# FFN weight loads and transposes moved from SyncE's queue to ScalarE's, the head reordered, convolution taps released tile by tile, a third quantised buffer

## The chip, the cores and the metric

The kernel runs on all 8 cores of one Trainium2 chip. Each core takes one sequence of 128 tokens by 512 features through the whole layer; the cores do not talk to each other. The metric is the device time of the slowest core in microseconds. The engines of a core are called by the profile's names: PE (TensorE), PEld (its weight loads), DVE (VectorE), ACT (ScalarE), POOL (GpSimd), SP (SyncE, which only issues DMAs). Each engine works through its own instructions in order; a wait on a semaphore holds everything behind it on that engine.

## What is computed

```python
x = x + mamba2(cond(x))            # L0_attn over L0_cond
x = x + ffn(cond2(x))              # L0_ffn over L0_cond2
# cond:   x @ W.T + 2 * low-rank of the top 2 of 8 experts (router with a language bias)
# mamba2: in_proj (512 -> 8192 gate, 8192 scan, 2*8*128 B and C, 128 dt), depthwise convolution of
#         4 taps and silu, one chunk of 128: M = (C B^T) * exp(segsum(A dt)), y = M X + D hs,
#         y * silu(gate), RMS norm over 8 groups of 1024, out_proj (8192 -> 512)
# cond2:  x @ W.T + 0.5 * low-rank of one of 5 adapters
# ffn:    RMS norm, x rounded to -127..127 per token, Wg, Wu (1376 x 512) and Wd (512 x 1376)
#         rounded to -127..127 per row, silu(gate) * up, rounded again, down, scaled back
```

## The kernel before

Everything is one hand-written program per engine, with semaphores between them.

**Head.** PE makes the router's logits, the product with the conditioning weight (`cwt`, in two halves), the low-rank part and `hT`, the features by tokens. From `hT` it makes dt; ACT, POOL and DVE turn dt into a softplus (`softplus_part` on DVE) and into `parts`, which POOL writes to memory and reads back as `rows`.

**The 16 quarters.** The 8192 scan and gate columns go in 16 steps, q = 0 to 15, of four 128-column tiles (QT = 4). In step q: PE transposes `hs` (`turn_hs`, L1021), projects the scan columns of step q+2 (`project_conv`, L982 into psH), spreads the decay sums of q+1 (`spread`, L1009), multiplies `LM` by `X` (`scan_product`, L1030), projects the gate of q+1 (`project_gate`, L982 into psG) and adds step q-1 to the output (`out_product`, L1058). DVE makes `X` (`times_dt`, L743), multiplies the decays by G (`decay_times_g`, L739), runs the convolution taps (`taps`, L716), the running sum of q+1 (`scan`, L731), then `skip_and_gate` (L749, L755), which leaves `xg` of step q. ACT does the base tap (`conv_in`, L504), the exponentials (`decay`, L528), silu of the convolution (`conv_act`, L516), and from `xg` the scaled copy `xn` (`normed`, L535), the squares (L541) and silu of the gate of q+1 (`gate_act`, L522). POOL adds squares.

**The FFN weights, in the same steps.** 15 units: 11 of gate and up rows (two tiles, 512 KB each), 4 of down rows (704 KB each). A unit u is loaded into one of three `raw` buffers (`load_raw`), DVE takes its greatest values and their inverses (`raw_scales`, L781 to L785), POOL scales and rounds it in place (`round_raw`, L442) and keeps it as bf16 in `q_raw` (`keep_raw`, L451), and a DMA transpose brings it into `guT` or `wdT` (`turn_raw`: two transposes for a unit of gate and up rows, one larger for a unit of down rows). `raw_scales(u)` waits for the load of u. On DVE `raw_scales(0)` stands after the taps of the third B/C tile, `raw_scales(1)` in step 0, and `raw_scales(q+2)` in step q right behind `skip_and_gate(q)`:

```python
skip_and_gate(q)
if q == NQ - 3:
    taps(NBC + NQ - 1)
if q + 1 < NQ and unit_of(q + 1) is not None:
    raw_scales(unit_of(q + 1))          # unit_of(q) = q + 1 below N_UNITS = 15
```

`keep_raw(u)` waits until the transposes that read its `q_raw` buffer before have landed; `load_raw(u)` waits until unit u-3 is kept.

**SP's queue.** SP issues all weight loads: `wq` (the projections, six slots, 1 MB each, reused when PE has projected), `wo` (the output projection, four slots, 1 MB), the raw units and their transposes, interleaved by one written order per step (`load_raw(q+2)`, `turn_raw(q-2)`, two `load_w`, one `load_wo`).

**Tail.** After step 15: adapter product, FFN norm, rounding, gate and up, down. It starts with the transposes all landed.

Of the kernel before, what the change touches and what calls it, by code (L numbers as in the profile page):

```python
# [53 lines left out]
EARLY = NQ - N_LATE  # L54
WARM_NORM, WARM_ROUND = 12, 16
W_SLOTS = 6
WO_SLOTS = 4
RAW_SLOTS = 3

# [20 lines left out]
def build(nc, x_tok, x_t, lang_id, label_id, cond_wt, cond_rt, cond_at, cond_bt, in_wdt, in_w, conv_w, conv_b,  # L80
          dt_bias, a_log, d_col, norm_col, out_w, cond2_wt, lora_at, lora_bt, rms_w, w_gate_up, w_down, out):
    ctx = ExitStack()
    with ctx:
# [49 lines left out]

        idi = sb("idi", [1, 1], I32)
# [7 lines left out]
        gexp = sb("gexp", [P, NE, RC], F32)  # L142
        lows = sb("lows", [P, SEQ], F32)
        Hg = sb("Hg", [P, SEQ], F32)
# [4 lines left out]
        sp, xa = (sb("t_" + n, [P, SEQ], F32) for n in "sp xa".split())  # L149
        parts = sb("parts", [P, PARTS, SEQ], BF16)  # L150
# [7 lines left out]
        LM = [sb(f"LM{i}", [P, QH, SEQ], F32) for i in range(2)]  # L158
# [12 lines left out]
        q_raw = [sb(f"q_raw{i}", [P, FP], BF16) for i in range(2)]  # L171
# [56 lines left out]
        consts, dve_consts = sem("consts"), sem("dve_consts")  # L228
# [16 lines left out]
        turned = [sem(f"turned{i}") for i in range(2)]  # L245
# [25 lines left out]
        def turns_before(u):  # L271

            return 16 * sum(turns_of(v) for v in range(u % 2, u, 2))
# [5 lines left out]
        def _(sy):  # L279
# [12 lines left out]
            def load_raw(u):  # L292

                need(sy, raw_kept, u - RAW_SLOTS + 1)
                to, at = raw[u % RAW_SLOTS], raw_loaded[u % RAW_SLOTS]
                if u < N_GU:
                    sy.dma_start(to[:, 0:GU_UNIT * DM].rearrange("p (i d) -> p i d", i=GU_UNIT), w_gate_up[u]).then_inc(at, 16)
                else:
                    sy.dma_start(to[:], w_down[u - N_GU]).then_inc(at, 16)

            def turn_raw(u):

                sy.wait_ge(raw_kept, u + 1)
                if u < N_GU:
                    for i in range(GU_UNIT):
                        n = GU_UNIT * u + i
                        sy.dma_start_transpose(guT[:, :, n * P:(n + 1) * P], q_raw[u % 2][:, i * DM:(i + 1) * DM]  # L307
                                               ).then_inc(turned[u % 2], 16)
                else:
                    sy.dma_start_transpose(wdT[:, :, (u - N_GU) * P:(u - N_GU + 1) * P], q_raw[u % 2][:]  # L310
                                           ).then_inc(turned[u % 2], 16)

# [7 lines left out]
            for i in range(W_SLOTS):  # L320
# [4 lines left out]
                if i == 3:  # L325
                    load_raw(0)
# [5 lines left out]
            load_raw(1)  # L332
# [18 lines left out]
            turn_raw(N_UNITS - 1)  # L351
# [19 lines left out]
        def _(pool):  # L371
# [73 lines left out]
            def keep_raw(u):  # L445

                pool.wait_ge(raw_round, u + 1)

                need(pool, turned[u % 2], turns_before(u))
                n = GU_UNIT * DM if u < N_GU else FP  # L450
                nc.gpsimd.tensor_scalar(q_raw[u % 2][:, 0:n], raw[u % RAW_SLOTS][:, 0:n], 1.0, -ROUND, ALU.mult, ALU.add).then_inc(raw_kept, 1)  # L451
# [43 lines left out]
        def _(act):  # L495
            A = nc.scalar.activation

            def conv_in(c, done):
# [61 lines left out]

            act.wait_ge(hpar_kept, 1)
# [12 lines left out]
            act.wait_ge(conv_loaded, CONV_LOADS)  # L574
            conv_in(0, bc_index(0) + 1)
# [10 lines left out]
            for q in range(NQ):  # L586
# [13 lines left out]
                if q + 1 < NQ:  # L600
                    gate_act(q + 1)
# [654 lines left out]
```

## Time and profile before

| | us |
|---|---|
| median of 3 runs (lowest, highest) | 279.29 (278.55, 302.84) |
| the profiled execution: its own time | 278.12 |
| its span on the slowest core (all cores: 274.7 to 276.4) | 276.4 |
| PE / PEld busy | 260.7 / 206.5 |
| DVE / ACT / POOL busy | 212.7 / 132.3 / 83.2 |

The span runs from the first to the last instruction of the program on one core. Granted TensorE clock is 0.998 to 1.000 on all cores. An engine's busy time is the union of its instructions; what a DMA takes is told by its issue (on the queue of an engine, marked q) and its time to landing. A timeline row is: start, duration, engine, source line, operation, what it writes and reads, shape, count, and in brackets the idle time of the engine just ahead and what ended it.

### The profile page before, as it was taken

The numbers are of one execution on the slowest core, as the hardware profiler recorded it, in microseconds if no ns is written. First come the engines' busy times: TensorE is split into PE (matmuls) and PEld (weight loads), VectorE is DVE, ScalarE is ACT, GpSimd is POOL, SyncE is SP. The second block draws the span as 40 slices with busy tenths as digits, with TensorE's granted clock in tenths as the row PEclk, the third lists the DMA queues.
The fourth block names the chain that finished last, engine by engine and source line by source line (L and its number), as shares of the span: only waits on it lengthen the run. The fifth ranks groups of instructions, "written<-read, shape, count | busy, mean of one in ns | idle before, by whom it ended". The sixth has DMA issues, their size and how long they took to land.

```text
span 276.4 us, 5019 instructions; the slowest of 8 cores (274.7 to 276.4 us)
## 1 busy us (share of the span) xinstructions
PE 260.7 (94%) x1859; PEld 206.5 (75%) x1859; DVE 212.7 (77%) x534; ACT 132.3 (48%) x274; POOL 83.2 (30%) x126
## 2 busy tenths in 40 slices
PE   3799799999999997999999999999999999999995
PEld 3789798998787876787877878787878777546444
DVE  2313799999699769786997899699969998633494
ACT  1017445785636265436645473626265456522220
POOL 1006140034060505133850605061543712200140
PEclk9999999999999999999999999999999999999999
DMA  7999999999999999999999999999999990403401
GB/s 139 364 329 334 344 325 347 335 336 301 134 272 318 338 291 359 306 337 327 313 338 281 357 289 372 247 394 244 399 327 307 344 241 31 152 2 92 157 0 42
DMA packets 30376, 74.37 MB, mean 269 GB/s; under 512 B 19715, under 2 KB 20143, under 8 KB 23439
## 3 DMA queue, kind: packets, MB, share of 16 engines
q1 hardware_dynamic: 30055, 73.82, 89.2%
q8 instruction: 15, 0.25, 0.4%
q0 software_dynamic: 144, 0.20, 0.2%
q14 instruction: 10, 0.08, 0.1%
q10 hardware_dynamic: 152, 0.02, 0.0%
HBM read 69.33 MB, written 0.37 MB: 252 GB/s over the span
## 4 chain that ended last, share of the span: by engine, by line
PE 63%; DMA 16%; DVE 10%; ACT 3%; POOL 3%; SPq 2%; issue 1%; POOLq 0%; DVEq 0%; ACTq 0%
PE psG L982 15%; PE psH L982 14%; PE psO L1058 14%; DMA guT<-q_raw 13%; DVE cv L716 5%; PE psY L1030 4%; DMA cwt<-cond_wt 3%; PE psH L1058 3%; PE psS L1009 2%; PE psT L1021 2%; POOL q_raw L451 2%; SPq L307 2%; PE psH L959 1%; ACT cv L504 1%; PE psH L1194 1%
## 5 line engine op out<-in xcount | busy, mean ns | idle before, releaser
L982 PE MATMUL psH<-hT,wq 128*128 128x128 f32 x640 | 74.9, 275 | 2.2 <-DVE cv L716 2.2
L982 PEld LDWEIGHTS psH<-hT,wq 128*128 128x128 f32 x640 | 72.9, 192 | 2.8 <-DVE cv L716 2.8
L716 DVE SCALAR_TENSOR_TENSOR cv<-psH,cw,cv 128x127 f32<-128x127 f32 (+2 forms) x240 | 63.1, 337 | 4.6 <-ACT cv L504 3.7
L982 PE MATMUL psG<-hT,wq 128*128 128x128 f32 x512 | 61.3, 278 | 0.0
L982 PEld LDWEIGHTS psG<-hT,wq 128*128 128x128 f32 x512 | 58.4, 192 | 2.2 <-issue 2.2
L504 ACT ACTIVATE cv<-psH,cb,cw 128x128 f32<-128x128 f32 x80 | 30.1, 456 | 51.3 <-PE psH L982 51.3
L1058 PE MATMUL psO<-wo,xn 128*128 128x512 f32 x112 | 50.6, 593 | 0.0
L451 POOL TENSOR_SCALAR q_raw<-raw 128x1024 bf16<-128x1024 f32 (+1 forms) x15 | 17.5, 1166 | 94.8 <-DMA guT<-q_raw 89.4
L731 DVE TENSOR_TENSOR_SCAN LM<-psS,keep_gt 128x512 f32<-128x512 f32 x32 | 37.2, 1202 | 0.0
L1058 PEld LDWEIGHTS psO<-wo,xn 128*128 128x128 f32 x112 | 20.1, 190 | 19.8 <-issue 16.2
L535 ACT ACTIVATE xn<-xg,ncol 128x128 f32<-128x128 f32 x64 | 20.4, 389 | 29.2 <-DVE xg L755 29.2
L528 ACT ACTIVATE LM<-LM 128x512 f32<-128x512 f32 x32 | 19.2, 626 | 16.6 <-DVE LM L731 16.5
L739 DVE TENSOR_TENSOR LM<-LM,G 128x512 f32<-128x512 f32 x32 | 25.3, 832 | 2.3 <-ACT LM L528 2.3
L442 POOL TENSOR_SCALAR raw<-raw,finv 128x512 f32<-128x512 f32 (+1 forms) x26 | 21.2, 824 | 16.6 <-DVE finv L785 16.6
L743 DVE TENSOR_TENSOR X<-psT,dts 128x512 f32<-128x512 f32 x16 | 11.0, 689 | 15.0 <-PE psT L1021 15.0
L781 DVE TENSOR_REDUCE fmax<-raw 128x2 f32<-128x1024 f32 (+1 forms) x15 | 19.7, 1317 | 0.0
L1030 PEld LDWEIGHTS psY<-LM,X 128*64 128x64 f32 x256 | 13.6, 136 | 6.8 <-issue 5.9
L749 DVE SCALAR_TENSOR_TENSOR y<-hs,dcol,psY 128x128 f32<-128x128 f32 x64 | 17.5, 334 | 1.2 <-PE psY L1030 1.2
L1030 PE MATMUL psY<-LM,X 128*64 128x128 f32 x256 | 17.5, 279 | 0.0
L388 POOL TENSOR_TENSOR sq<-sq 128x256 f32<-128x256 f32 x15 | 13.5, 899 | 13.3 <-ACT sq L541 13.3
L516 ACT ACTIVATE hs<-cv 128x512 f32<-128x512 f32 x20 | 12.7, 634 | 2.1 <-DVE cv L716 1.9
L1021 PEld LDWEIGHTS psT<-ident,hs 128*128 128x128 f32 x64 | 7.9, 141 | 7.2 <-issue 7.1
(216 smaller groups left out, 246.1 us busy)
## 6 DMA issues: line engine op xcount, KB each, us to landing
wq<-in_w SPq DMA_DIRECT2D x36, 1024.0 KB, 10.8
wo<-out_w SPq DMA_DIRECT2D x16, 1024.0 KB, 13.5
raw<-w_gate_up SPq DMA_DIRECT2D x11, 512.0 KB, 11.8
raw<-w_down SPq DMA_DIRECT2D x4, 704.0 KB, 9.8
gu_s<-ws_dram SPq DMA_DIRECT2D x1, 1408.0 KB, 7.9
cwt<-cond_wt SPq DMA_DIRECT2D x2, 512.0 KB, 7.5
c2wt<-cond_wt SPq DMA_DIRECT2D x1, 1024.0 KB, 5.7
guT<-q_raw SPq DMA_TRANSPOSE x22, 10.4
```

The lines of the kernel that those rows point to most:

```text
L442: last = nc.gpsimd.tensor_scalar(part, part, finv[:, u % RAW_SLOTS, i:i + 1], ROUND, ALU.mult, ALU.add)
L451: nc.gpsimd.tensor_scalar(q_raw[u % 2][:, 0:n], raw[u % RAW_SLOTS][:, 0:n], 1.0, -ROUND, ALU.mult, ALU.add).then_inc(raw_kept, 1)
L504: last = A(cv[c % 2][:, i, :], psH[c % 2][:, i * P:(i + 1) * P], ACT.Identity, bias=cb[:, n:n + 1], scale=cw[:, n, PAD:PAD + 1])
L528: A(part, part, ACT.Exp).then_inc(exp_done, 1)
L535: A(xn[q % 2][:, i, :], xg[q % 2][:, i, :], ACT.Copy, scale=ncol[:, QT * q + i:QT * q + i + 1]).then_inc(xn_done, 1)
L716: V.scalar_tensor_tensor(cv[c % 2][:, i, back_:SEQ], psH[c % 2][:, i * P:i * P + SEQ - back_], cw[:, QT * c + i, k:k + 1], cv[c % 2][:, i, ...
L731: V.tensor_tensor_scan(LM[q % 2][:, half * QH // 2:(half + 1) * QH // 2, :].rearrange("p h t -> p (h t)"), psS[half][:], keep_gt[:].rearra ...
L739: V.tensor_tensor(LM[q % 2][:, heads, :], LM[q % 2][:, heads, :], G[:, heads, :], ALU.mult).then_inc(m_done, 1)
L781: V.tensor_reduce(fmax[:, 0:n], data, AX.X, ALU.max, apply_absolute_value=True).then_inc(raw_stats, 1)
L982: last = M(ps[:, t * P:(t + 1) * P], wq[i % W_SLOTS][:, k, t * P:(t + 1) * P], hT[:, k, :], start=k == 0, stop=k == KT - 1)
L1030: last = M(psY[HP * (h % 2):HP * (h % 2 + 1), h // 2 * P:(h // 2 + 1) * P], X[q % 2][:, h, :], LM[q % 2][:, h, :], start=True, stop=True)
L1058: last = M(out_bank(q)[:], xn[q % 2][:, i, :], wo[q % WO_SLOTS][:, i, :], start=q % 2 == 0 and i == 0, stop=q % 2 == 1 and i == QT - 1)
```

## The change

`load_raw` and `turn_raw` are now functions of ACT's program, and what they issue goes out on ACT's queue. SP keeps `wq`, `wo` and the small loads. On ACT, `load_raw(0)` stands behind the first `conv_in`, `load_raw(1)` behind the `conv_in` of the first scan tiles, and in step q `turn_raw(q)` and then `load_raw(q+2)` stand behind `gate_act(q+1)`. There are three `q_raw` buffers instead of two. `raw_scales` on DVE and `round_raw`, `keep_raw` on POOL stand where they stood.

Further: the base tap signals DVE after each 128-column tile instead of after four (`conv_base`, one count a tile; `taps` still waits for all four of its tile group); ACT's softplus steps, the dt product on PE and `softplus_part` on DVE go behind the first projection; the transpose of dt and DVE's copy of it go later; PE multiplies a constant tile 20 times before the logits and 18 times behind them (`keep_awake`); the head's products change places; `sum_squares` goes behind `project_gate`. `LM` shares its memory with buffers of the head.

```diff
@@ sync: gone, with all calls @@
-            def load_raw(u):
-                need(sy, raw_kept, u - RAW_SLOTS + 1)
...
-            def turn_raw(u):
-                sy.wait_ge(raw_kept, u + 1)
...
             for q in range(NQ):
-                if q < N_UNITS - 2:
-                    load_raw(q + 2)
-                if q >= 2:
-                    turn_raw(q - 2)
                 if 2 * q + 9 < NBC + 2 * NQ:
                     load_w(2 * q + 9)
@@ scalar @@
+            def load_raw(u):
+
+                need(act, raw_kept, u - RAW_SLOTS + 1)
+                to, at = raw[u % RAW_SLOTS], raw_loaded[u % RAW_SLOTS]
+                if u < N_GU:
+                    act.dma_start(to[:, 0:GU_UNIT * DM].rearrange("p (i d) -> p i d", i=GU_UNIT), w_gate_up[u]).then_inc(at, 16)
+                else:
+                    act.dma_start(to[:], w_down[u - N_GU]).then_inc(at, 16)
+
+            def turn_raw(u):
+
+                act.wait_ge(raw_kept, u + 1)
+                if u < N_GU:
+                    for i in range(GU_UNIT):
+                        n = GU_UNIT * u + i
+                        act.dma_start_transpose(guT[:, :, n * P:(n + 1) * P], q_raw[u % TURN_SLOTS][:, i * DM:(i + 1) * DM]
+                                               ).then_inc(turned[u % TURN_SLOTS], 16)
...
                 for i in range(QT):
                     n = QT * c + i
-                    last = A(cv[c % 2][:, i, :], psH[c % 2][:, i * P:(i + 1) * P], ACT.Identity,
-                             bias=cb[:, n:n + 1], scale=cw[:, n, PAD:PAD + 1])
-                last.then_inc(conv_base, 1)
+                    A(cv[c % 2][:, i, :], psH[c % 2][:, i * P:(i + 1) * P], ACT.Identity,
+                      bias=cb[:, n:n + 1], scale=cw[:, n, PAD:PAD + 1]).then_inc(conv_base, 1)
...
+            conv_in(0, bc_index(0) + 1)
+            load_raw(0)
             act.wait_ge(hpar_kept, 1)
             act.wait_ge(dt_done, 1)
...
             conv_in(NBC, hs_index(0) + 1)
+            load_raw(1)
...
                 if q + 1 < NQ:
                     gate_act(q + 1)
+                if q < N_UNITS:
+                    turn_raw(q)
+                if q + 2 < N_UNITS:
+                    load_raw(q + 2)
                 if q == NQ - 3:
@@ gpsimd @@
-                need(pool, turned[u % 2], turns_before(u))
+                need(pool, turned[u % TURN_SLOTS], turns_before(u))
@@ vector @@
-                dve.wait_ge(conv_base, c + 1)
+                dve.wait_ge(conv_base, QT * (c + 1))
@@ tensor @@
+            pe.wait_ge(warm_ready, 1)
+            keep_awake(WARM_START)
             pe.wait_ge(x_loaded, 16)
...
+            keep_awake(WARM_LOAD)
...
-                if q >= 2 and q % 2 == 0:
+                if q == NQ - 2:
                     sum_squares(q // 2 - 1)
...
                 if q < NQ - 2:
                     project_gate(q + 1)
+                if 2 <= q < NQ - 2 and q % 2 == 0:
+                    sum_squares(q // 2 - 1)
```

ACT's instructions in steps 1 and 2 before (names as in the program; the numbers behind them tell buffers apart; line numbers are those of the kernel before):

```order
L535 ACTIVATE xn_77<-xg_133,ncol 128x128 x4
L541 ACTIVATE sq<-xg_133 128x512
L522 ACTIVATE gate_129<-psG 128x512
L528 ACT_TABLE_LOAD
L528 ACTIVATE LM_125<-LM_125 128x512 x2
L504 ACTIVATE cv_120<-psH,cb,cw 128x128 x4
```

The same place in the changed program (its line numbers and its buffer numbers are its own):

```order
L530 ACTIVATE xn_77<-xg_134,ncol 128x128 x4
L536 ACTIVATE sq<-xg_134 128x512
L517 ACTIVATE gate_130<-psG 128x512
L488 DMA_TRANSPOSE guT<-q_raw_143 128x4x128 x2
L478 DMA raw_78<-w_gate_up 128x1024
L523 ACT_TABLE_LOAD
L523 ACTIVATE LM_81<-LM_81 128x512 x2
L500 ACTIVATE cv_123<-psH,cb,cw 128x128 x4
```

Two transposes of unit 1 and the load of unit 3 (its buffer is raw_78) stand between the gate of step 2 and the exponentials of step 2. On DVE the rows around `raw_scales` in step 1 read alike in both programs; here they are from the kernel before, with the same unit 3 in raw_78:

```order
L731 SCALAR_TENSOR_TENSOR LM_125<-psS,keep_gt 128x512 x2
L749 SCALAR_TENSOR_TENSOR y_131<-hs_123,dcol,psY 128x128 x4
L755 TENSOR_TENSOR xg_133<-y_131,gate_130 128x512
L781 TENSOR_REDUCE fmax<-raw_78 128x2
L783 TENSOR_SCALAR ws<-fmax 128x2
L785 RECIPROCAL finv<-ws 128x2
L743 TENSOR_TENSOR X_127<-psT,dts 128x512
L739 TENSOR_TENSOR LM_125<-LM_125,G 128x512 x2
```

Nothing moved on DVE here: the read of unit 3 is the next instruction behind the one that writes `xg`, and `xg` is what ACT's row `xn` reads.

SP's queue before, in its steps 1 and 2 (raw units, transposes, projection weights `wq`, output weights `wo`):

```order
L297 DMA raw_78<-w_gate_up 128x1024
L285 DMA wq_71<-in_w 128x2048
L285 DMA wq_66<-in_w 128x2048
L290 DMA wo_74<-out_w 128x2048
L347 DMA acc<-x_tok 128x512
L297 DMA raw_79<-w_gate_up 128x1024
L307 DMA_TRANSPOSE guT<-q_raw_141 128x4x128 x2
L285 DMA wq_67<-in_w 128x2048
```

and the same place in the changed program:

```order
L289 DMA wq_71<-in_w 128x2048
L289 DMA wq_66<-in_w 128x2048
L294 DMA wo_74<-out_w 128x2048
L323 DMA acc<-x_tok 128x512
L289 DMA wq_67<-in_w 128x2048
```

The raw loads and the transposes are gone from it; the rest keeps its order.

## Rows read from the trace of the kernel before

**Rows 1.** The page: busy time of each engine; the chain's share by engine.

```profile
PE 260.7 (94%) x1859; PEld 206.5 (75%) x1859; DVE 212.7 (77%) x534; ACT 132.3 (48%) x274; POOL 83.2 (30%) x126
PE 63%; DMA 16%; DVE 10%; ACT 3%; POOL 3%; SPq 2%; issue 1%; POOLq 0%; DVEq 0%; ACTq 0%
```

**Rows 2.** Waits of PE between 55 and 135 us: waiter, releaser: total, times, longest.

```profile
PE psT L1036 <- POOL sqsum L395: 1.9, 2, 1.5
```

**Rows 3.** Timeline of SP: start, duration, issue (unit 6, then transposes of unit 2).

```profile
91.15 0.35 SPq L297 DMA_DIRECT2D raw<-w_gate_up  x1
91.54 6.55 SPq L307 DMA_TRANSPOSE guT<-q_raw  x2
```

**Rows 4.** Timeline of DVE through steps 3, 4 and 5.

```profile
97.06 0.69 DVE L755 TENSOR_TENSOR xg<-y,gate 128x512 f32<-128x512 f32 x1
97.67 1.21 DVE L781 TENSOR_REDUCE fmax<-raw 128x2 f32<-128x1024 f32 x1
...
100.03 0.69 DVE L743 TENSOR_TENSOR X<-psT,dts 128x512 f32<-128x512 f32 x1 [0.75 <-PE psT L1021]
102.04 1.29 DVE L739 TENSOR_TENSOR LM<-LM,G 128x512 f32<-128x512 f32 x2 [1.31 <-ACT LM L528]
...
109.70 0.69 DVE L755 TENSOR_TENSOR xg<-y,gate 128x512 f32<-128x512 f32 x1
110.31 1.21 DVE L781 TENSOR_REDUCE fmax<-raw 128x2 f32<-128x1024 f32 x1
...
114.57 0.69 DVE L743 TENSOR_TENSOR X<-psT,dts 128x512 f32<-128x512 f32 x1 [1.39 <-PE psT L1021]
...
118.99 0.75 DVE L773 SCALAR_TENSOR_TENSOR acc<-psO,r_col,acc 128x512 f32<-128x512 f32 x1 [0.66 <-POOL r_col L401]
...
123.03 0.69 DVE L755 TENSOR_TENSOR xg<-y,gate 128x512 f32<-128x512 f32 x1
```

**Rows 5.** Timeline of ACT behind `xg` of steps 3 and 4.

```profile
97.78 1.28 ACT L535 ACTIVATE xn<-xg,ncol 128x128 f32<-128x128 f32 x4 [4.93 <-DVE xg L755]
...
99.49 0.57 ACT L522 ACTIVATE gate<-psG 128x512 f32<-128x512 f32 x1
...
112.85 0.57 ACT L522 ACTIVATE gate<-psG 128x512 f32<-128x512 f32 x1
```

**Rows 6.** By tile, `guT`, `wdT`, `raw`: count, ns min/median/max, first and last start.

```profile
L307 SPq DMA_TRANSPOSE guT<-q_raw x22: 1179/2155/8312, 59.3 to 195.5; - x22
L310 SPq DMA_TRANSPOSE wdT<-q_raw x4: 4158/4752/9850, 200.2 to 222.1; - x4
L781 DVE TENSOR_REDUCE fmax<-raw x15: 1203/1210/1614, 37.9 to 214.2; 128x2 f32<-128x1024 f32 x11, 128x1 f32<-128x1408 f32 x4
DMA to landing us min/median/max: 9.1/11.2/18.5
```

**Rows 7.** DMA issues: count, KB each, median us from issue to landing.

```profile
c2wt<-cond_wt SPq DMA_DIRECT2D x1, 1024.0 KB, 5.7
xT<-x_t SPq DMA_DIRECT2D x1, 256.0 KB, 2.8
rows<-seg_rows POOLq DMA_DIRECT2D x3, 32.0 KB, 6.5
```

**Rows 8.** Timeline of DVE: `xg` of step 0 and of step 13.

```profile
59.56 0.69 DVE L755 TENSOR_TENSOR xg<-y,gate 128x512 f32<-128x512 f32 x1
225.36 0.69 DVE L755 TENSOR_TENSOR xg<-y,gate 128x512 f32<-128x512 f32 x1
```

**Rows 9.** The chain in order of time: start, us, what.

```profile
10.40 0.85 PE psG L959 x4
20.71 0.37 ACT t_au L563
106.98 3.68 PE psG L982 x32
```

**Rows 10.** Timeline of PE: the first `spread`.

```profile
46.85 0.60 PE L1009 MATMUL psS<-rows,pick 48*128 48x512 bf16 x2
```

**Rows 11.** Timeline of ACT: the last gate, and `xn` of step 15.

```profile
241.12 0.60 ACT L522 ACTIVATE gate<-psG 128x512 f32<-128x512 f32 x1
242.53 1.28 ACT L535 ACTIVATE xn<-xg,ncol 128x128 f32<-128x128 f32 x4 [0.82 <-DVE xg L755]
```

**Rows 12.** Windows: busy by engine, granted clock, DMA share, GB/s.

```profile
106.00:119.00 13.00, 12.41 (x88) 9.90 (x90) 10.84 (x29) 6.20 (x13) 4.62 (x9) 1.00 1.07 321
```

More of the change, by code:

```diff
@@ L58 @@
 RAW_SLOTS = 3
+TURN_SLOTS = 3
 def bc_index(j):
@@ L132, in build @@
         in_tail, in_late = [in_wq[0], in_wq[0] + 4 * slot], [in_wq[0] + 4 * slot, in_wq[1]]
+        LM, in_LM = region_of(lambda: [sb(f"LM{i}", [P, QH, SEQ], F32) for i in range(2)])
         idi = sb("idi", [1, 1], I32)
@@ L169, in build @@
         acc = sb("acc", [P, DM], F32)
-        q_raw = [sb(f"q_raw{i}", [P, FP], BF16) for i in range(2)]
+        q_raw = [sb(f"q_raw{i}", [P, FP], BF16) for i in range(TURN_SLOTS)]
         fmax = sb("fmax", [P, GU_UNIT], F32)
@@ L244, in build @@
         raw_stats, raw_round, raw_kept = sem("raw_stats"), sem("raw_round"), sem("raw_kept")
-        turned = [sem(f"turned{i}") for i in range(2)]
+        turned = [sem(f"turned{i}") for i in range(TURN_SLOTS)]
         wsT_ready, wsT_kept = sem("wsT_ready"), sem("wsT_kept")
@@ L271, in turns_before @@
         def turns_before(u):
-            return 16 * sum(turns_of(v) for v in range(u % 2, u, 2))
+            return 16 * sum(turns_of(v) for v in range(u % TURN_SLOTS, u, TURN_SLOTS))
         block = ctx.enter_context(nc.Block())
@@ L946, in _, with keep_awake @@
             turn = nc.tensor.transpose
+            def keep_awake(products):
+                for _ in range(products):
+                    M(psO[:, 0:2 * P], warm[:, 0:P], warm[:], start=True, stop=True)
+            pe.wait_ge(warm_ready, 1)
+            keep_awake(WARM_START)
             pe.wait_ge(x_loaded, 16)
@@ L969, in _ @@
             last.then_inc(low_done, 1)
+            dense(1, range(1, 2))
             pe.wait_ge(gexp_done, 1)
@@ L972, in _ @@
             turn(psT[:, 0:SEQ], gexp[:].rearrange("p e r -> p (e r)"), ident[:]).then_inc(gt_done, 1)
+            dense(1, range(2, KT))
             pe.wait_ge(hg_done, 1)
@@ L1061, in out_product @@
                     last.then_inc(o_ready, 1)
-            pe.wait_ge(wdt_loaded, 16)
             for k in range(KT):
                 pe.wait_ge(h_kept[k % 2], k // 2 + 1)
-                last = M(psO[:, 0:SEQ], wdt[:, k, :], hT[:, k, :], start=k == 0, stop=k == KT - 1)
-            last.then_inc(dt_done, 1)
             for j in range(NBC):
                 project_conv(j, bc_index(j))
-                if j == 1:
+                if j == 0:
+                    pe.wait_ge(wdt_loaded, 16)
+                    for k in range(KT):
+                        last = M(psO[:, 0:SEQ], wdt[:, k, :], hT[:, k, :], start=k == 0, stop=k == KT - 1)
+                    last.then_inc(dt_done, 1)
+                if j >= 2:
+                    gram(j - 2)
+                if j == 2:
                     pe.wait_ge(dt_pool, DT_SP)
                     turn(psO[:, P:2 * P], sp[:], ident[:]).then_inc(dtT_done, 1)
-                if j >= 2:
-                    gram(j - 2)
             project_conv(NBC, hs_index(0))
@@ L1156, in _ @@
             low_rank(1)
-            for i in range(2):
-                pe.wait_ge(turned[i], turns_before(N_UNITS + (N_UNITS + i) % 2))
+            for i in range(TURN_SLOTS):
+                pe.wait_ge(turned[i], 16 * sum(turns_of(v) for v in range(i, N_UNITS, TURN_SLOTS)))
             keep_clock(psH[0], WARM_NORM)
```

67 lines of the change are left out of this document (27 added, 40 removed).

## Prediction

> **What bounds the kernel now.** I read the page first: PE is busy for 260.7 of 276.4 us and holds 63% of the chain that ended last [rows 1]. Then PE's waits: between 55 and 135 us it waited 1.9 us in all, both times for POOL's sum of squares [rows 2]. So from about 55 to 240 us PE sets the pace. From `xg` of step 0 to `xg` of step 13 (starts 59.56 and 225.36) is 165.8 us for 13 steps, 12.75 us a step [rows 8]. The reader should see three more things before costing the edit.
>
> DVE has little to spare. From the read of unit 5 (97.67) to the end of `xg` of step 4 (109.70 + 0.69 = 110.39) is 12.72 us, of which it was idle for 0.75 and 1.31: 10.66 us of work. From the read of unit 6 (110.31) to the end of `xg` of step 5 (123.72) is 13.41, less 1.39 and 0.66: 11.36 [rows 4]. The mean is 11.0 us of DVE's own work a step, so about 1.75 us of 12.75 is slack.
>
> The raw loads have a long lead. SP issued unit 6 at 91.15 [rows 3]; DVE read it at 110.31 [rows 4], 19 us later. The median raw load takes 11.2 us to land, the fastest 9.1 [rows 6]. The lead hides all of it.
>
> Where DVE reads. In step q the instruction behind `xg` of q is the read of unit q+2: `xg` ends at 97.75 and the read starts at 97.67 in the trace, back to back [rows 4]. ACT's `xn` of step q waits for that same `xg` (4.93 us idle, released by it at 97.78) [rows 5].
>
> **The change: raw loads.** On ACT the load of unit q+2 now stands in step q behind `xn`, the squares, the gate of q+1 and the transposes of unit q. `xn` of q needs `xg` of q. DVE, which has just made `xg` of q, wants unit q+2 at once. So the load cannot be issued before DVE is already waiting for it, and everything behind `raw_scales` on DVE (the decays times G, `X`, the taps, the running sum, the next `xg`) waits too; PE's `scan_product` waits for those, and `xg` of q+1 starts ACT's next round. The lead of 19 us becomes a closed loop, once a step, for q = 0 to 12. Its length:
>
> - ACT from the end of `xg` to the end of the gate: 99.49 + 0.57 - 97.75 = 2.31 us in step 3, 112.85 + 0.57 - 110.39 = 3.03 in step 4 [rows 4, 5]. Mean 2.7.
> - Issuing two transposes. No ACT queue issued one before; on SP one takes 1.18 us at least, 2.16 in the median and 8.31 at most [rows 6]. Both values above the least were taken in a queue full of other loads; ACT's queue is empty when it comes to them, since its last raw load is a step old. I take two at 1.18, 2.4 us.
> - From issue to landing of 512 KB. Below: 2.8 us, the 256 KB of `xT` as the first DMA of all [rows 7]. Above: 9.1 us, the fastest raw load in the crowded queue [rows 6]. The 1 MB of `c2wt` in a quiet queue took 5.7 [rows 7], which puts 512 KB between, at some 3.8; two transposes go ahead of it in the same queue, 0.26 MB or about 1.2 us at a rate somewhat below the 321 GB/s of the busy stretch [rows 12]. I take 5.0, nearer to the quiet end because a slower step asks less of the DMA engines: 3.7 MB a step in 21 us instead of 12.75.
> - DVE's own work: 11.0.
>
> The loop is 11.0 + 2.7 + 2.4 + 5.0 = 21.1 us a step. In steps 9 and 10 it loads down rows: 704 KB, 0.6 us more at 321 GB/s, and the read takes 1.61 instead of 1.21 us [rows 6], so 22.1. In steps 11 and 12 the one transpose of a down unit takes 4.16 instead of two at 1.18 [rows 6], so 23.9. Nine steps at 21.1, two at 22.1 and two at 23.9 make 281.9 us, 116.1 more than the 165.8 of now.
>
> The Trainium skill (DMA: Bandwidth & Descriptors, Issuing engines are not separate DMA queues) states that DMAs issued by SP and ACT run on the same 16 DMA engines and interleave, and that issuing from more engines only saves the sequencer's issue time. By that the raw load would land as in the crowded queue, 9.1 us, and the loop would be 25.2 us and the time some 450; by the quiet rows it is the 5.0 above. The trace shows the issue time that SP would save, 6.55 us for two transposes in rows 3, and no step here waits for SP.
>
> **The rest of the change.** Behind it:
>
> - Head. Dense products of 0.425 us each at 10.40 (0.85 for two) against 0.23 once PE is under way (3.68 for 16) [rows 9]; `keep_awake` and the new order may give back some 4 us there. But the first `spread` at 46.85 [rows 10] also needs `rows`, which come from dt by way of ACT, POOL and two DMA trips (6.5 us the second [rows 7]). ACT's first dt step, at 20.71 now [rows 9], goes behind the first `conv_in` and a load, so it starts no earlier, and `rows` do not either. I give the head and the taps by tile 1 us together (bounds: 3 gained, 2 lost if `rows` come late).
> - `sum_squares` behind the gate: the 1.9 us of PE's waits [rows 2] are inside steps that DVE now paces. Nothing. Without that cover it would gain 1.9.
> - Third `q_raw` buffer: POOL stops waiting for transposes, but POOL is not on the loop. Nothing.
> - Tail. Units 13 and 14 are transposed by ACT in steps 13 and 14: 4.2 us each ahead of the last exponentials and between the gate at 241.12 and `xn` of step 15 at 242.53 [rows 11], which PE's last output products need. Part of it lies beside PE's work; I charge 4 us in all (bounds 2 and 8).
>
> **Sum.** 276.4 + 116.1 - 1 + 4 = 395.5 us of span, plus the 1.7 us that the profiled execution lay above its span (278.12 against 276.4): 397.2, say 397 us. That execution is 1.2 us under the median of the runs, 279.29, which is within what a measurement of this kernel can tell from no change, about 2%.
>
> Lowest by these rows: a landing of 2.8 us makes the loop 18.9 and the 13 steps 253.3 us; with 3 gained in the head and a tail of 2, 365 us. Highest: a landing of 9.1 makes the loop 25.2, the 13 steps 335.2 and the time 450.
>
> **Rivals.**
>
> - *The load lands fast.* 2.8 us as for the first DMA: 365 us. For it: the queues run dry inside a 21 us step. Against it: two transposes in front of it and twice the bytes. Chance 0.07.
> - *PE slows too.* PE would be idle for about 8 of 21 us. In the rows it gave a product every 0.425 us after a mostly idle start and every 0.23 later [rows 9], at a granted clock of 1.00 (2.4 GHz) in the busy stretch [rows 12]. If every step ran at the slow rate, PE's 12.75 us would be 24 and outlast the loop by 2.9: 397 + 13 x 2.9 = 435 us. Against it: only products of the head showed that rate. Chance 0.10.
> - *The transposes hold up the load.* If DMA engines take one small transpose packet for each large weight packet, the two transposes and the raw load behind them finish only once SP's loads of the step have; a landing of 10 us makes the loop 26.1 and the time 397 + 13 x 5 = 462 us. For it: DMA is fully booked now (share 1.07 in [rows 12]). Against it: three 1 MB loads a step leave half of 21 us free. Chance 0.09. The Trainium skill (DMA: Bandwidth & Descriptors, Queues, rings and completion order) states that an engine takes turns between its queues packet by packet; no run so far has transposes and weights in two queues.
> - *The wait is hidden: not slower.* DVE's slack is 1.75 us a step; if ACT's part and the landing together stay under that, the loop does not bind and the kernel gains the 1.9 of [rows 2] and the 1 of the head, some 275 us. It decides at 1.75 us between `xg` and the landing, where the least by rows is 2.31 + 2.36 + 2.8 = 7.5. Only an error in my reading of the order could bring it. Chance 0.03.
>
> The forecast, the closed loop near 21 us, has 0.71 (its own range 373 to 425, a landing between 3.5 and 7). The range of 364 to 440 takes in the fast landing and the slow PE and leaves out the held-up transposes and the hidden wait, 0.12. Slower by over 2%: 0.97; within 2%: 0.02; faster by over 2%: 0.01.
>
> **What would show it.** Right: DVE idle some 10 us a step ahead of the read of `raw`, released by the raw load, for 13 of 15 units; `xg` 21 us apart until step 13; POOL no longer waiting for transposes; the chain made of raw loads and DVE, not of PE. Wrong step by step: two transposes issued by ACT in more than 2.4 us; a raw landing away from 5.0; projections slower than 0.23 us a product; steps 13 to 15 not 4 us longer. Wrong altogether: DVE finds unit q+2 landed when it has made `xg` of q.

## The result, and the profile after

The changed kernel takes 429.36 us (median of 6 runs, 420.53 to 441.69) against 279.89 of the kernel before. The forecast was 397 us, with a range of 364 to 440. Some executions of a kernel come out longer than its others, often with a lower granted clock on one die: without them (420.53, 421.98 and 423.14 us are left of this kernel) the change is 1.51 times as long, 95% interval 1.503 to 1.516, and the profiled execution, 435.58 us, is one of the longer ones.

Its span is 434.1 us on core 6 (the cores lie between 406.2 and 434.1); its rows below are from core 6, and where the cores differ their range stands beside it. Its page, busy times, then the chain by engine, then the chain by line:

```profile
PE 313.8 (72%) x1895; PEld 246.8 (57%) x1897; DVE 213.5 (49%) x535; ACT 132.4 (30%) x274; POOL 87.0 (20%) x126
...
PE 33%; DMA 28%; DVE 22%; ACT 6%; ACTq 4%; issue 4%; POOL 1%; POOLq 0%
DMA raw<-w_gate_up 19%; PE psH L996 9%; DMA raw<-w_down 6%; PE psG L996 6%; DVE cv L718 6%; DVE LM L733 5%; DVE fmax L783 4%; ACTq L488 4%; DVE LM L741 3%; PE psO L1072 2%; PE psH L1072 2%; ACT xn L530 2%; PE psO L953 2%; DMA rows<-seg_rows 2%; PE psT L1035 2%
```

DVE did the same work as before (213.5 us against 212.7 [rows 1]) in a span 158 us longer. On the chain, where PE had 63% [rows 1], it has 33%; raw loads (19% and 6%), DVE and ACT have the most of the rest. The waits of core 6: waiter, releaser, us in total, times, longest.

```profile
DVE fmax L783 <- DMA raw<-w_gate_up: 115.6, 9, 17.8
...
PE psT L1035 <- DVE r_col L770: 51.9, 7, 10.6
PE psY L1044 <- DVE LM L741: 42.2, 8, 12.0
DVE fmax L783 <- DMA raw<-w_down: 37.5, 4, 11.9
...
DVE LM L733 <- PE psS L1023: 12.2, 8, 3.3
```

DVE waits for a raw unit 13 times, 153.1 us in all. The 158 us that the span grew by are nearly this one number (on the eight cores DVE waits 135.8 to 155.8 us for raw). PE waits for DVE in turn. One step in DVE's rows (start, us, engine and line, what; in brackets the idle time ahead and what ended it):

```profile
156.18 1.22 DVE L783 TENSOR_REDUCE fmax<-raw 128x2 f32<-128x1024 f32 x1 [12.99 <-DMA raw<-w_gate_up]
...
166.11 0.69 DVE L757 TENSOR_TENSOR xg<-y,gate 128x512 f32<-128x512 f32 x1
177.01 1.22 DVE L783 TENSOR_REDUCE fmax<-raw 128x2 f32<-128x1024 f32 x1 [10.22 <-DMA raw<-w_gate_up]
...
185.88 2.34 DVE L733 TENSOR_TENSOR_SCAN LM<-psS,keep_gt 128x512 f32<-128x512 f32 x2 [1.50 <-PE psS L1023]
```

and in ACT's and its queue's, between that `xg` and the read of the next unit:

```profile
167.03 0.63 ACT L511 ACTIVATE hs<-cv 128x512 f32<-128x512 f32 x1
167.13 1.21 ACTq L488 DMA_TRANSPOSE guT<-q_raw  x1
167.57 0.97 ACT L530 ACTIVATE xn<-xg,ncol 128x128 f32<-128x128 f32 x3
168.38 1.33 ACTq L488 DMA_TRANSPOSE guT<-q_raw  x1
...
169.25 0.57 ACT L517 ACTIVATE gate<-psG 128x512 f32<-128x512 f32 x1
169.74 0.72 ACTq L478 DMA_DIRECT2D raw<-w_gate_up  x1
```

`xg` ends at 166.80, the load goes out at 169.74, lands at 176.99, and DVE reads at 177.01. This is the predicted loop, round by round. The rows also show that ACT's queue issued the first transpose at 167.13, while the engine was still at the instruction ahead of `xn`, and the second at 168.38, while it was at `xn`: issue and computation overlap, which the sum had added up.

From the end of `xg` of step 0 (67.02) to that of step 13 (375.61) are 308.6 us, 23.7 a step, where it was 12.75 [rows 8]. On the eight cores it is 22.5 to 23.9 a step.

### The profile page after: what moved, and what is told of

It is laid out like the page before. It is cut to its first block, busy times and chain, and to the rows that moved or that the text cites. A ratio compares the mean times of both kernels' runs of the same rounds, so it can differ in the third digit from the quotient of the medians.

```text
span 434.1 us, 5094 instructions; the slowest of 8 cores (406.2 to 434.1 us)
## 1 busy us (share of the span) xinstructions
PE 313.8 (72%) x1895; PEld 246.8 (57%) x1897; DVE 213.5 (49%) x535; ACT 132.4 (30%) x274; POOL 87.0 (20%) x126
## 4 chain that ended last, share of the span: by engine, by line
PE 33%; DMA 28%; DVE 22%; ACT 6%; ACTq 4%; issue 4%; POOL 1%; POOLq 0%
DMA raw<-w_gate_up 19%; PE psH L996 9%; DMA raw<-w_down 6%; PE psG L996 6%; DVE cv L718 6%; DVE LM L733 5%; DVE fmax L783 4%; ACTq L488 4%; DVE LM L741 3%; PE psO L1072 2%; PE psH L1072 2%; ACT xn L530 2%; PE psO L953 2%; DMA rows<-seg_rows 2%; PE psT L1035 2%
## 5 line engine op out<-in xcount | busy, mean ns | idle before, releaser
L783 DVE TENSOR_REDUCE fmax<-raw 128x2 f32<-128x1024 f32 (+1 forms) x15 | 19.9, 1325 | 153.1 <-DMA raw<-w_gate_up 115.6
L996 PE MATMUL psH<-hT,wq 128*128 128x128 f32 x640 | 87.1, 302 | 2.2 <-DVE cv L718 1.7
L996 PEld LDWEIGHTS psH<-hT,wq 128*128 128x128 f32 x640 | 85.6, 219 | 3.0 <-DVE cv L718 2.3
L996 PE MATMUL psG<-hT,wq 128*128 128x128 f32 x512 | 75.3, 317 | 0.0
L996 PEld LDWEIGHTS psG<-hT,wq 128*128 128x128 f32 x512 | 72.1, 229 | 4.8 <-issue 4.8
L1044 PE MATMUL psY<-LM,X 128*64 128x128 f32 x256 | 24.4, 347 | 57.1 <-DVE LM L741 42.2
L1044 PEld LDWEIGHTS psY<-LM,X 128*64 128x64 f32 x256 | 18.9, 175 | 65.5 <-DVE X L745 54.3
L1072 PE MATMUL psO<-wo,xn 128*128 128x512 f32 x112 | 56.0, 645 | 0.0
L1035 PE MATMUL psT<-ident,hs 128*128 128x128 f32 x64 | 12.9, 339 | 51.9 <-DVE r_col L770 51.9
L417 POOL TENSOR_SCALAR raw<-raw,finv 128x512 f32<-128x512 f32 (+1 forms) x26 | 25.7, 999 | 93.0 <-DVE finv L787 92.9
L733 DVE TENSOR_TENSOR_SCAN LM<-psS,keep_gt 128x512 f32<-128x512 f32 x32 | 37.3, 1206 | 12.2 <-PE psS L1023 12.2
L523 ACT ACTIVATE LM<-LM 128x512 f32<-128x512 f32 x32 | 19.3, 626 | 73.8 <-DVE LM L733 73.7
L376 POOL TENSOR_TENSOR r_col<-r_col 128x1 f32<-128x1 f32 x8 | 6.7, 839 | 66.3 <-DVE r_col L770 66.3
```

Source lines behind the costliest of these rows:

```text
L417: last = nc.gpsimd.tensor_scalar(part, part, finv[:, u % RAW_SLOTS, i:i + 1], ROUND, ALU.mult, ALU.add)
L523: A(part, part, ACT.Exp).then_inc(exp_done, 1)
L733: V.tensor_tensor_scan(LM[q % 2][:, half * QH // 2:(half + 1) * QH // 2, :].rearrange("p h t -> p (h t)"), psS[half][:], keep_gt[:].rearra ...
L783: V.tensor_reduce(fmax[:, 0:n], data, AX.X, ALU.max, apply_absolute_value=True).then_inc(raw_stats, 1)
L996: last = M(ps[:, t * P:(t + 1) * P], wq[i % W_SLOTS][:, k, t * P:(t + 1) * P], hT[:, k, :], start=k == 0, stop=k == KT - 1)
L1035: last = turn(psT[:, i * P:(i + 1) * P], hs[(NBC + q) % 2][:, i, :], ident[:])
```

## The experiments

Twelve kernels ran, in three sets of four; the kernels of a set share a chip and its runs of the kernel before.

### The move alone, and the rest alone

`e5_only_move` is the kernel before with only this edit (cut: the two functions, the loads of units 0 and 1 and the last transpose move with it to the places of the change):

```diff
@@ sync @@
-                if q < N_UNITS - 2:
-                    load_raw(q + 2)
-                if q >= 2:
-                    turn_raw(q - 2)
@@ scalar, behind gate_act(q + 1) @@
+                if q < N_UNITS:
+                    turn_raw(q)
+                if q + 2 < N_UNITS:
+                    load_raw(q + 2)
```

`e2_rest_only` is the changed kernel with the opposite edit: loads and transposes back on SP, all else as changed.

> The kernel before with one part of the change: loads and transposes of the raw units on ACT's queue at the places of the change; two quantised buffers, old head, old taps. The closed loop: xg about 23 us apart until step 13, 405 to 420 us, the changed kernel less the head's 7 us. If the loss needs the third buffer, the head or the moved sum of squares too: under 350 us.

> The changed kernel with loads and transposes of the raw units back in SP's queue, in the order of the kernel before; head, taps by tile, third buffer and sum of squares stay changed. The closed loop: 280 to 288 us, slower than before by the head alone (xg of step 0 was 6.8 us later in the trace of the change), less the 1.9 us of waits for the sum of squares. A loss that sits in the head or in the taps: over 350 us.

Measured beside a kernel before of 278.48 us: the move alone 425.54 and 430.06 us (median of all four runs 431.58), the rest alone 280.32. The move alone was expected at 405 to 420; its head is shorter, as expected (`xg` of step 0 at 60.88 us on its slowest core, 67.02 in the change), but its 13 steps are not (311.4 us, 308.6 in the change). DVE's waits for raw with the move alone:

```profile
DVE fmax L779 <- DMA raw<-w_gate_up: 117.9, 9, 23.6
...
DVE fmax L779 <- DMA raw<-w_down: 36.5, 4, 10.3
```

154.4 us, as in the whole change. The move is the cause: alone it costs as much as the whole change. The rest costs 1.8 us, less than 1%, by one execution of each kernel.

### Opening the loop by a unit of lead

`e1_lead` is the changed kernel with each load a unit earlier:

```diff
             conv_in(NBC + 1, hs_index(1) + 1)
+            load_raw(2)
...
-                if q + 2 < N_UNITS:
-                    load_raw(q + 2)
+                if q + 3 < N_UNITS:
+                    load_raw(q + 3)
```

> The changed kernel with every raw unit loaded one step earlier: unit 2 ahead of the steps, and unit q+3 instead of q+2 in step q, at the same place on ACT, behind the same two transposes. The closed loop (DVE waits in step q for a load that ACT can only issue after xg of q): the loop is gone, DVE's idle time ahead of the reads of raw falls from 153 us to under 20, xg is about 13 us apart and the time falls to 280 to 295 us, the head's 7 us of loss staying. ACT's transposes as the cause: they are issued as before, so more than half of the 140 us of loss stays, over 350 us. PE's clock as the cause: it stays under 0.9 in the steps and the time over 350 us.

Measured: 337.74 us (329.04 to 346.98), between the two expectations. DVE's 153 us of waiting shrank to 35.0, so the loop was what made it; but even 329 is far above the 280 to 295 expected if the loop were all. ACT shows what stands there instead:

```profile
74.01 0.60 ACT L517 ACTIVATE gate<-psG 128x512 f32<-128x512 f32 x1
74.02 17.09 ACTq L488 DMA_TRANSPOSE guT<-q_raw  x2
91.15 0.58 ACTq L478 DMA_DIRECT2D raw<-w_gate_up  x1
91.76 1.28 ACT L523 ACT_TABLE_LOAD   x1 [17.15 <-issue]
```

Issuing two transposes took 17.09 us, and all of ACT stood behind it for 17.15. That is a second cost, which the closed loop had hidden.

### Loads and transposes apart

In `e3_loads_back` the loads return to SP's queue and the transposes stay on ACT; in `e4_turns_back` the other way round. `e6_load_first` keeps both on ACT and swaps their order, `e10_lead_first` does that with the lead of `e1_lead`:

```diff
@@ e3_loads_back, scalar; load_raw as before in sync @@
                 if q < N_UNITS:
                     turn_raw(q)
-                if q + 2 < N_UNITS:
-                    load_raw(q + 2)
@@ e4_turns_back, scalar; turn_raw as before in sync @@
-                if q < N_UNITS:
-                    turn_raw(q)
                 if q + 2 < N_UNITS:
                     load_raw(q + 2)
@@ e6_load_first (e10_lead_first: with q + 3, and load_raw(2) ahead of the steps) @@
-                if q < N_UNITS:
-                    turn_raw(q)
                 if q + 2 < N_UNITS:
                     load_raw(q + 2)
+                if q < N_UNITS:
+                    turn_raw(q)
```

> The raw loads go back to SP's queue, to their places in the kernel before (the load of unit q+2 first in step q); the transposes stay on ACT behind the gate of the next step. If the closed loop through the loads is the whole cause, the loads are early again, DVE waits at most a few us for raw and the time is 280 to 292. If the transposes on ACT's queue cost by themselves (in the run with the loads a unit ahead, two of them landed 17 to 27 us after their issue and held ACT's issue for 6.6 and 10.4 us), POOL waits for turned transposes, ACT's exponentials of a step come late, and the time is above 300.

> The transposes go back to SP's queue, to their places in the kernel before; the loads stay on ACT behind the gate. The loop xg, ACT, load, DVE stays closed in any theory. If the transposes issued just ahead are what makes a gate/up unit land 9 us behind its issue where 5.0 was forecast, the landing falls to about 6, the way through ACT is shorter by what the issue of the transposes still takes there, and a step takes 19 to 20.5 us where it took 23.7: 375 to 392. If the projection weights of SP's queue set the landing, it stays about 9 and the time is 405 to 425.

> In step q the load of unit q+2 is issued ahead of the transposes of unit q, both still on ACT behind the gate. The loop stays closed. If the transposes ahead of the load set its landing, it falls from 9 to 5 or 6 us and the time is 375 to 395; if the traffic of SP's queue sets it, it stays about 9, only the issue of the transposes leaves the loop, and the time is 405 to 425.

> As the run with the loads a unit ahead (337.74), but in step q the load of unit q+3 is issued ahead of the transposes of unit q. If the stall of that run (26.9 us of DVE for one unit, landed 33 us after its issue) came from transposes that stood ahead of the load on the same queue, the stall is gone or below 10 us and the time is 283 to 305. If the load itself starves beside the projection weights of SP's queue, the stall stays above 20 us and the time is above 320.

On the chip of this set the kernel before took 303.15 to 304.63 us, in every execution with at least two cores at a granted clock of 0.90 and spans of 299.8 to 302.9. Its other cores, at 0.98 or above, have spans of 275.3 to 283.3. A time of the four kernels divided by 304 thus shows less than what the edit costs; they are read by the spans and steps of their eight cores, against these cores and the 164 to 166 us that the 13 steps take in the trace of the kernel before.

**Transposes alone on ACT (e3):** 331.65 us (320.39 to 344.37). The "above 300" of the second theory decides nothing here, since the kernel before is above 300 on this chip too; the cores do. At clocks of 0.93 to 0.96 their spans are 301.6 to 320.3, and the 13 steps take 188.6 to 209.1 us, 24 to 45 more than before. DVE waits for no raw unit. Waits of its slowest core:

```profile
POOL q_raw L440 <- DMA guT<-q_raw: 75.9, 7, 16.8
ACT L537 <- issue: 45.8, 6, 15.7
DVE LM L751 <- ACT LM L537: 40.4, 6, 12.7
```

A transpose landed 20.3 us after its issue in the median (16.6 to 22.5 on the eight cores). ACT stood for 45.8 us ahead of the exponentials while its queue issued, and DVE waited 40.4 for them. The queues on the same page (q1 is SP's, q10 ACT's: packets, MB, share of 16 engines):

```profile
q1 hardware_dynamic: 12327, 69.50, 69.5%
q10 hardware_dynamic: 17880, 4.35, 19.4%
```

A packet of ACT's transposes is 243 bytes (4.35 MB in 17,880), one of SP's loads 5.6 KB (69.50 in 12,327). The Trainium skill (DMA: Bandwidth & Descriptors, Queues, rings and completion order) states that a DMA engine takes turns between queues packet by packet; landing times of 20 us for 128 KB agree with such turns, though no run here shows single turns.

**Loads alone on ACT (e4):** 375.3 us, 1.237 times the 304 (interval 1.226 to 1.248), just inside the 375 to 392 expected of a shorter loop. On the slowest core `xg` of step 0 ends at 63.61 and of step 13 at 322.40, 19.9 us a step (18.6 to 19.9 on the eight). The load now goes out some 0.9 us behind `xg` (3.6 in the change), with no transpose ahead of it, and a gate and up unit lands after 6.7 us in the mean of units 3 to 10 (8.6 in the change; on the eight cores 5.8 to 7.2 and 6.1 to 8.6). DVE still waits 77.8 and 24.4 us for raw. The spans of 357.6 to 373.0 and the 13 steps of 242 to 259 us are some 75 to 95 us above those of the kernel before. So the closed loop alone costs that much and is the larger of the two causes.

**Load ahead of the transposes (e6):** 382.88 us, 1.245 times the 304 (1.224 to 1.266). The load goes out 0.1 to 0.9 us behind `xg`, but lands as late as before: 9.3 us in the mean of units 3 to 10 on the slowest core, 6.8 to 9.3 on the eight. The transposes of the step, ahead of the load in the change, were not what made the landing slow. In the mean of the eight cores it is 7.2 us in the change, 7.5 here and 6.4 in e4: transposes on the same queue count for about 1 us, their place ahead of the load for nothing. The landing followed the second theory, the time the range of the first: I had expected only a small gain from the shorter way through ACT, and it was worth 3.0 us a step (20.7 from 23.7).

**Lead, load first (e10):** 344.51 us, the spans of its cores 313.0 to 344.3, and not for the reason expected of a time above 320. The load is early (DVE waits for raw 16.3 us in all), but ACT stands behind the issue of transposes for 60.6 us at the exponentials and 24.1 at `conv_in`:

```profile
74.55 0.35 ACTq L478 DMA_DIRECT2D raw<-w_gate_up  x1
74.94 20.04 ACTq L488 DMA_TRANSPOSE guT<-q_raw  x2
95.02 1.28 ACT L523 ACT_TABLE_LOAD   x1 [19.88 <-issue]
```

### Both cures together

`e14_lead_turns_back` has the lead of e1 and the transposes on SP as in e4.

> The loads stay on ACT but a unit ahead (unit 2 before the steps, unit q+3 in step q); the transposes go back to SP's queue. If the change costs by exactly two things, the loop through the loads (opened here by the lead) and the transposes that hold ACT's issue (gone here), DVE waits less than 10 us for raw in all, no issue of ACT takes over 1 us, and the time is within 3% of the kernel before beside it, as that of the change without the move was (ratio 0.99 to 1.03). If the 13 loads on ACT cost by themselves, or starve beside SP's weights, the ratio is 1.06 or more.

Measured: 286.38 us beside a kernel before of 279.58, 1.024 times (one execution each, so without an interval). No issue of a load on ACT took over 0.36 us. What is left of DVE's waits:

```profile
DVE fmax L797 <- DMA raw<-w_gate_up: 6.7, 1, 6.7
...
DVE fmax L797 <- DMA raw<-w_down: 3.9, 1, 3.9
```

10.6 us, just over the 10 expected. So the 150 us are two things: the loop through the loads, and ACT held by the issue of transposes. The lead alone leaves 51 us over the kernel before (329.04 against 278.48, one execution each), the transposes moved back alone 75 to 95 by the cores of e4, both leave 7. On SP's queue the transposes also take long (13.9 us for one issue at most), but there only SP stands behind them.

### Does PE's clock set the time?

`e7_fill` puts 40 constant products in front of `scan_product` in steps 1 to 13:

```diff
                 pe.wait_ge(x_done, q + 1)
                 need(pe, y2_done, QT * q)
+                if 0 < q < NQ - 2:
+                    for _ in range(FILL):
+                        M(psY[:, 0:2 * P], warm[:, 0:P], warm[:], start=True, stop=True)
```

> The changed kernel with 40 constant products of 256 columns on PE ahead of each scan product of steps 1 to 13, written to psY, which the scan product then overwrites; they give PE work where it waits for DVE. The closed loop: the granted clock rises from 0.80 towards 1.0, products come every 0.23 us, but xg stays 20 to 24 us apart and the time stays within 25 us of the changed kernel's 422. PE's clock as the cause: with the clock up the time falls to under 340 us.

Measured: 469.36 us. The fill stood behind PE's wait for `X`, where DVE waits for PE next, and so lengthened the loop itself:

```profile
L1044 PE MATMUL psY<-warm 128*128 128x256 bf16 x520 | 71.2, 307 | 43.2 <-DVE X L746 43.2
```

71.2 us of fill, 40 us more time where at most 25 were expected, and a mean clock of 0.80 to 0.86 in the profiled execution instead of near 1.0. It doesn't separate clock from waiting. Two other traces narrow the question: from the landing of the load to the end of the next `xg` the 13 rounds take 155.1 to 157.9 us on the cores of the change, at a clock of 0.73 to 0.78 in the steps, and 152.8 to 158.1 on those of e4, at 0.80 to 0.88. Between these clocks that part of the round hardly differs; what a clock of 1.00 would give there stays open.

### The head

Three kernels leave loads and transposes on SP as `e2_rest_only` does. `e12_rest_no_warm` also drops the constant products, `e13_rest_dt_first_warm` puts dt and its softplus ahead of the first projection again, `e11_rest_old_head` does both:

```diff
@@ e12, e11 @@
-WARM_START, WARM_LOAD = 20, 18
+WARM_START, WARM_LOAD = 0, 0
@@ e13, e11: tensor; ACT's and DVE's softplus likewise @@
+            pe.wait_ge(wdt_loaded, 16)
...
+                last = M(psO[:, 0:SEQ], wdt[:, k, :], hT[:, k, :], start=k == 0, stop=k == KT - 1)
+            last.then_inc(dt_done, 1)
```

> The change without the move and without the 38 constant products; dt stays behind the first projection. If the constant products are what makes the head late (4.45 and 4.02 us of PE ahead of the work), xg of step 0 ends near 60 to 61 and the ratio is 0.985 to 1.00. If the late dt alone makes it late (the rows landed 1.8 us after PE wanted them), PE's wait for rows grows to 4 or 5 us, xg of step 0 still ends at 62.5 to 64 and the ratio is 1.00 to 1.01.

> The change without the move, with dt and its softplus ahead of the first projection again and the 38 constant products kept. If the late dt makes the head late, the wait of PE for rows (1.8 us) is gone and xg of step 0 ends near 62; ratio 0.995 to 1.005. If the constant products do, xg of step 0 ends at 63 to 64 and the ratio is 1.00 to 1.01.

> The change without the move (loads and transposes on SP), without the 38 constant products, and with dt and its softplus ahead of the first projection again. If these two edits of the head make xg of step 0 end 3.6 us later (63.84 against 60.25), it ends at 60 to 61 here, and with the 1.9 us of PE's wait for the summed squares gone the time is 0.985 to 0.998 of the kernel before. If something else of the head costs, xg of step 0 still ends at 62.5 or later and the ratio is 1.00 to 1.01.

The first `spread` of each, of e2, e12 and e11:

```profile
49.40 0.60 PE L1046 MATMUL psS<-rows,pick 48*128 48x512 bf16 x2 [1.76 <-DMA rows<-seg_rows]
```

```profile
49.34 0.60 PE L1046 MATMUL psS<-rows,pick 48*128 48x512 bf16 x2 [2.81 <-DMA rows<-seg_rows]
```

```profile
46.46 0.60 PE L1045 MATMUL psS<-rows,pick 48*128 48x512 bf16 x2
```

The late dt is the cause: with it the `rows` come late and PE waits for them, with dt first there is no wait. `xg` of step 0 ends at 60.4 us before, at 60.8 in e2, 62.0 in e12 and 58.7 in e11 (means of 8 cores, which lie up to 5 us apart), and at 58.1 in e13 (the 4 cores whose clock was 1.00). The expectations went by the slowest core: 60.25 before, 63.84 in e2, 63.75 in e12, 59.85 in e11. Behind the wait the clock is lower too: from 46.5 us to `xg` of step 0 it is 0.87 to 0.90 on the cores of e2 and e12, and 1.00 on those of e11 and of the kernel before. The constant products cost nothing by these means, against one of the expectations. e12 took 279.24 to 280.23 us, no gain; of e13 the 4 cores at a clock of 1.00 have spans of 270.3 to 274.8, like e11's 271.2 to 274.0. **e11 took 275.75 us, twice, against 279.58 of the kernel before on the same chip: 1.4% less.** In the mean of 8 cores its gain is 1.7 us at the end of step 0 and 0.6 in the 13 steps (163.9 instead of 164.5); the 1.9 us of PE's waits for the squares [rows 2] were thus not won in full, and the 13 steps of e2 and e12, where the squares moved too, take 164.7 and 164.8. It is the fastest version here; with a single such time of the kernel before it has no interval.

## Why the prediction held, and which of its steps did not

The mechanism held. DVE waits for the raw load 13 times, `xg` of q releases the load of q+2, PE no longer makes the pace (though it keeps 33% of a chain that the prediction wanted "not of PE"), and POOL no longer waits for transposes. The rival *hidden wait* is refuted by 153 us of waiting. The sum was 38.6 us of span short on core 6 (434.1 against 395.5), and 10.7 short on core 0 (406.2):

| | predicted | core 6 | difference | the eight cores |
|---|---|---|---|---|
| to `xg` of step 0 | 59.25 | 67.02 | +7.8 | 60.7 to 67.4 |
| 13 rounds: end of `xg` to issue of the load | 69.9 | 46.7 | -23.2 | 44.6 to 49.4 |
| 13 rounds: issue to landing | 67.4 | 106.2 | +38.8 | 89.4 to 106.2 |
| 13 rounds: landing to end of `xg` | 144.6 | 155.7 | +11.1 | 155.1 to 157.9 |
| behind `xg` of step 13 | 54.35 | 58.5 | +4.1 | 50.8 to 59.6 |

That the time came out inside the range is in part luck: on core 6 a term that was 23 us too large stood against others that were 62 too small in all. The prediction's own highest sum, 450 us, lay outside its range of 364 to 440 and had no chance of its own.

**ACT's part was too dear.** "I take two at 1.18, 2.4 us" was near (1.345 us in the median now, from 1.21 to 2.51), but the queue issues while the engine is still at the instructions ahead of the transposes, so the 2.4 should not have been added to the 2.7: measured 3.6 us together. One transpose of a down unit took 1.41 us, not the 4.16 taken from SP's queue:

```profile
L488 ACTq DMA_TRANSPOSE guT<-q_raw x22: 1212/1345/2507, 68.0 to 312.0; - x22
...
L491 ACTq DMA_TRANSPOSE wdT<-q_raw x4: 1286/1411/1429, 337.0 to 391.0; - x4
```

**The landing was the step that failed:** "I take 5.0, nearer to the quiet end because a slower step asks less of the DMA engines." By tile and by issue it was:

```profile
DMA to landing us min/median/max: 4.6/8.4/12.5
```

```profile
raw<-w_gate_up ACTq DMA_DIRECT2D x11, 512.0 KB, 9.0
raw<-w_down ACTq DMA_DIRECT2D x4, 704.0 KB, 5.6
```

9.0 us for gate and up units on core 6 (medians of 6.9 to 9.7 on the eight) is near the 9.1 of the crowded queue [rows 6]; the 13 landings sum to 89.4 to 106.2 us on the eight cores, between the 67.4 taken and the 121 that 9.1 makes. The Trainium skill (DMA: Bandwidth & Descriptors, Issuing engines are not separate DMA queues) states that DMAs run on the same 16 engines and interleave whichever engine started them; these landings on a second queue, longer than the quiet rows gave, agree with it. The section also states that issuing from several engines saves only the time of initiating a DMA, usually small beside the DMA itself. In `e1_lead` the issue of two transposes took 17.09 us of ACT, and they landed 25.5 and 19.3 us after their issue began, so here the measurement decides. The mean traffic is indeed low, 165 to 170 GB/s between 94 and 310 us, but not when the load goes out. SP's queue in the round shown above:

```profile
144.11 0.33 SPq L289 DMA_DIRECT2D wq<-in_w  x1
147.55 0.33 SPq L294 DMA_DIRECT2D wo<-out_w  x1
151.56 14.94 SPq L289 DMA_DIRECT2D wq<-in_w  x2
169.83 0.33 SPq L294 DMA_DIRECT2D wo<-out_w  x1
```

SP's weights wait for PE to free their buffers, and PE moves when DVE does; so `wo` goes out at 147.55, 0.4 us behind the raw load at 147.15, and at 169.83, 0.09 behind that at 169.74. `e6_load_first`, with 9.3 us and no transposes of its step ahead, shows that the transposes ahead of the load were not the reason. Over units 4 to 10 on the eight cores a load landed after 6.6 us in the mean where two transfers of `wq` or `wo` were still under way or went out within 4.5 us of it (45 loads), and after 8.8 where there were three (11 loads). That `wo` and `wq` set the landing is read from these rows; no run took them away.

**DVE's part** was 0.9 us a round longer than "11.0". The loop has a branch through PE: `turn_hs` waits for `r_col`, which stands on DVE behind the late read (51.9 us of PE's waits), so `spread` and with it the running sum come late (DVE LM L733, 12.2 us, 7.3 of them in the 13 rounds). That is 7.3 of the 11.1; the rest is DVE's own work, 11.4 a round. The prediction had named `scan_product` as the only way that PE is held.

**Head.** The "1 us together" that was to be gained became 6.8 lost, 7.8 off the sum. The bound "2 lost if `rows` come late" named the cause and was too small:

```profile
51.05 1.03 PE L1023 MATMUL psS<-rows,pick 48*128 48x512 bf16 x2 [3.42 <-DMA rows<-seg_rows]
```

The `spread` starts 4.2 us later than in [rows 10]. The runs of the head explain this part. The rest goes with a clock that fell to 0.83 between 46.5 and 67 us, behind that wait (0.75 to 0.90 on the eight cores).

**Tail.** 8.1 us more than before, where "4 us in all" was charged. Behind `xg` of step 15, where neither a load nor a transpose is left, it is 38.8 us against 33.9 (columns: stretch, us, busy us of PE, PEld, DVE, ACT and POOL, granted clock, DMA share, GB/s; the kernel after, then before):

```profile
395.32:434.10 38.78, 34.30 (x141) 18.48 (x141) 16.48 (x40) 7.63 (x19) 4.71 (x6) 0.85 0.15 52
```

```profile
242.49:276.40 33.91, 29.16 (x141) 16.06 (x139) 16.45 (x41) 7.64 (x19) 4.72 (x6) 1.00 0.19 60
```

Same work at a clock of 0.85 instead of 1.00: 4.9 us. The remaining 3.3 us lie between `xg` of steps 13 and 14, where the clock is 0.81. Core 0 of the same execution has a clock of 1.00 from `xg` of step 13 on:

```profile
355.35:372.23 16.88, 16.54 (x104) 10.80 (x103) 12.69 (x32) 10.28 (x19) 3.38 (x6) 1.00 0.40 106
372.23:406.20 33.97, 28.94 (x139) 16.06 (x139) 16.46 (x40) 7.64 (x19) 4.74 (x6) 1.00 0.17 59
```

From `xg` of step 13 to that of step 15 it takes 16.9 us, 16.4 in the kernel before, and 34.0 behind that. So the transposes of units 13 and 14, for which the prediction charged 4 us, cost about half a microsecond, and the rest of core 6's 8.1 us goes with the clock.

**Rivals.** *PE slows too* was right of the clock and not of the loop. The granted clock was between 0.69 and 0.81 in the stretches of the steps, for example:

```profile
213.40:310.50 97.10, 65.04 (x382) 51.81 (x382) 45.86 (x104) 27.25 (x57) 18.86 (x23) 0.75 0.56 165
```

Sixteen products of a projection took 4.65 us in the mean of the 13 steps (3.74 to 6.01) in place of 3.78, not the 6.8 that 0.425 each would make, so PE never outlasted the loop. *The transposes hold up the load* is not what happened in the change (transposes landed after 6.0 us in the median) but is what happened once the loop was open: in `e1_lead` a unit issued at 65.85 landed at 99.03, behind two transposes that landed at 80.35 and 91.68.

## What to carry to other kernels

Before moving a load to another engine's queue, look for what that engine waits for just ahead of the new place: if it waits for the consumer of the load, prefetch turns into a closed loop, and the loop's length, not the load's, is what a step takes. Price the landing in such a loop by the crowded rows, because one late step can release all queues at the same moment (here `wo` went out within 0.4 us of the load in the two rounds shown). And when a wait is taken out, look again: here the second cost, transposes that hold the issuing engine, showed only with the first one gone.

## What was not expected of the hardware

- A DMA's issue on ACT's queue ran ahead of ACT's computation: the transposes that stand behind the gate were issued from 167.13 to 169.70, the gate ran from 169.25 to 169.83, and with no transpose ahead of it the load went out 0.1 to 0.3 us behind `xg` in the quickest rounds (e4, e6).
- Transposes of 128 KB on one queue landed after 20.3 us (e3) and 22.0 us (e10) in the median of the slowest core beside 1 MB loads on the other (16.6 to 22.5 and 7.1 to 22.0 on the eight cores), and after 6.0 us (5.3 to 6.3) in the change, where the mean busy share of the DMA engines is 0.43 to 0.60 in the steps. Their issue then held the engine: in e10 the first of two held ACT from 74.94 to 85.34, as the first transpose of the step before landed (85.64), the second until 94.99 (the other landed at 95.94). In e1 the same two issues ended at 80.66 and 91.11, the two landings were at 80.35 and 91.68.
